# Input and weight layouts prepared on the host, with the test of the weight bits moved to VectorE

### What does this kernel compute?

```
xz = x @ W_in + b_in;  xh, z = split(xz)                 # 256 -> 2 x 512
xh = silu(causal_conv(xh, conv_w, 4 taps) + conv_b)
Bmat = (xh @ W_x + b_x)[..., 16:]                        # 16 states
delta = softplus(xh @ W_dt + b_dt)                       # 512 -> 512
A = -exp(A_log)                                          # 512 x 16
for t:  h = exp(delta[t] * A) * h + delta[t] * Bmat[t] * xh[t];  y[t] = h.sum(-1)
x = layernorm(x + ((y + xh * D) * silu(z)) @ W_out + b_out)
h = silu(x @ w1_w.T * w1_s) * (x @ w2_w.T * w2_s)        # 256 -> 1024
h = gelu(h @ h1_w.T * h1_s)                              # 1024 -> 1024
h = gelu(h @ h2_w.T * h2_s)                              # 1024 -> 1024
x = layernorm(x + h @ w3_w.T * w3_s)                     # 1024 -> 256
```

### What does the change do?

- The host lays out x a second time, by channel (x_t), and the kernel loads xT from it by one DMA for each piece and batch; the turn XT on TensorE and its copy on ScalarE are gone. x by tokens is still loaded, for the residual.
- The host lays out the small vectors as columns and the feed-forward weights as the ring takes them. The 44 turns, the rounding copies, the comparisons and the stores from SBUF are gone.
- The weights are loaded to SBUF in 22 pieces of 128x1024 words, and VectorE puts their bits together (bitwise or): 10 ahead of the first period's scans, 12 in its steps 6 to 28. Then it masks the low 12 bits, converts and sums them for the flag.
- The 24 chunks are copied from the input to the scratch tensor, DRAM to DRAM, in steps 24 to 66 of the first period, and the ring's first four are loaded at step 69. SyncE has one program and no longer waits for the flag.
- The table of Silu is loaded before the first Silu's input is there; the first B projection and what follows it stand two steps later, behind the first delta projection; the residual's first x and the late weights are loaded later.

```diff
-    ("XT", 0): -32, ... ("BR", 0): -14, ... ("XT", 1): 4,            # PE_AT
+    ... ("BR", 0): -12, ...
-    ("XT", 0): -31, ... ("B", 0): -11, ... ("XT", 1): 8,             # ACT_AT
+    ... ("B", 0): -9, ...
-    ("STORE_B", 0): -10, ("LOAD_B", 0, 0): -6, ...                   # SP_AT
+    ("LOAD_XT", 0): -36, ("LOAD_XT", 1): 5, ("STORE_B", 0): -8, ("LOAD_B", 0, 0): -6, ...
-TURN_AT = ((-28, -23, -23), (-27, -23, -23), ... (55, 56, 56))
+CHECK_AT = (-29, -29, -25, -25, -25, -25, -24, -24, -24, -24, 6, 8, 10, 12, 14, 16, 18, 20, 22, 24, 26, 28)
+RELOAD_AT = (1, 3, 5, 7, 9, 11, 13, 15, 17, 19, 21, 23)
+LATE_AT = 8
+COPY_AT = tuple(24 + 11 * c // 6 for c in range(CHUNKS))
+RING_AT = 69
...
+            def load_xT(e, b):
+                sp.dma_start(xT[:], ins["x_t"][b, bass.ds(e * P, P), :].rearrange("p (k t) -> p k t", k=KM)
+                             ).then_inc(xT_loaded, 16)
+            load_xT(0, 0)
+            sp.dma_start(w_in[:, :, 0:DI], ins["w_in"][:, :, 0:DI]).then_inc(w_x_in, 16)
+            sp.dma_start(vec[:], ins["vectors"]).then_inc(small_in, 16)
+            sp.dma_start(b_b[:], ins["b_b"]).then_inc(small_in, 16)
...
+            for i in range(2):
                 load_piece(i)
+            sp.dma_start(w_b[:], ins["w_b"]).then_inc(w_dt_in, 16)
+            sp.dma_start(w_dt[:], ins["w_dt"]).then_inc(w_dt_in, 16)
+            sp.dma_start(w_in[:, :, DI:], ins["w_in"][:, :, DI:]).then_inc(w_z_in, 16)
+            for i in range(2, STAGES):                               # STAGES = 10, before 6
+                load_piece(i)
...
+            def copy_chunk(c):
+                src = ins["w_ffn"][c] if c < CHUNKS - 4 else ins["w3"][c - CHUNKS + 4]
+                sp.dma_start(w_scratch[c][:, 0:chunk_width(c)], src).then_inc(w_copied, 16)
...
+                        e = due(p, t, SP_AT["LOAD_XT", b])
+                        if e is not None and not is_first(2 * e + b):
+                            e1, b1 = before(e, b)
+                            for key in (("PX1", b1), ("PZ0", b1), ("PZ1", b1)):
+                                wait_full(sp, e1, key)
+                                sp.sem_inc(sp_passed, 1)
+                            load_xT(e, b)
...
+                    for i in reload(p, t):
+                        sp.wait_ge(bits_put, i + 1)
+                        load_piece(i + STAGES)
+                    if isinstance(p, int):
+                        if PERIOD * p + t == LATE_AT:
+                            load_late()
+                        if PERIOD * p + t in COPY_AT:
+                            copy_chunk(COPY_AT.index(PERIOD * p + t))
+                        if PERIOD * p + t == RING_AT:
+                            sp.wait_ge(w_copied, 16 * CHUNKS)
+                            for c in range(SLOTS):
+                                load_chunk(c)
...
-            def turn_x(e, b):
-                src = wait_full(act, e, ("XT", b))
-                nc.scalar.copy(xT[:], pairs(src[:])).then_inc(freed[BANK["XT", b]], 1)
...
+                if isinstance(n, int) and n == 0 and second:          # in take_xh
+                    act.preload_act_table_set(SILU)
+                    away[0] = True
...
-            def keep_turn(t):
-                src = wait_full_once(act, t + 1)
-                if t >= KEPT:
-                    act.wait_ge(kept_stored[t % KEPT], stored_count(t - KEPT))
-                nc.scalar.copy(kept[:, t % KEPT, :], src[:]).then_inc(rounded, 1)
...
-            def turn_weights(t):
...
-                    wait_freed(pe, e, ("XT", b))                     # in project
+                    pe.wait_ge(xT_loaded, 16 * (2 * e + b) + 16)
...
-            def compare_turn(t):
...
+            def put_bits(i):
+                dve.wait_ge(staged[i % STAGES], 16 * (i // STAGES + 1))
+                if i:
+                    dve.wait_ge(bits_put, i)
+                else:
+                    dve.wait_ge(bits_ready, 1)
+                nc.vector.tensor_tensor(bits[:], bits[:], stage[:, i % STAGES, :], ALU.bitwise_or).then_inc(bits_put, 1)
...
             def sum_different():
...
+                dve.wait_ge(bits_put, PIECES)
+                nc.vector.tensor_scalar(bits[:], bits[:], 0xFFF, None, ALU.bitwise_and).then_inc(masked, 1)
+                dve.wait_ge(masked, 1)
+                nc.vector.tensor_copy(dropped[:], bits[:]).then_inc(masked, 1)
+                dve.wait_ge(masked, 2)
+                nc.vector.reduce_sum(differ_all[:], dropped[:], mybir.AxisListType.X).then_inc(counted, 1)
```

More of the change, by code:

```diff
@@ L130, with checked, reload @@
 LOOP = (OVER + 1, LAST + 1 + FIRST)
[L136 to L143, removed]
+ONCE = [(COUNT_AT[1], COUNT_BANK)]
+def checked(p, t, lag):
+    return [i for i, at in enumerate(CHECK_AT) if isinstance(p, int) and at + lag == PERIOD * p + t]
+def reload(p, t):
+    return [i for i, at in enumerate(RELOAD_AT) if isinstance(p, int) and at == PERIOD * p + t]
 def is_count(p, t, which):
     return isinstance(p, int) and COUNT_AT[which] == PERIOD * p + t
-A_AT = ACT_AT["SILU_U", 0] - 1
+A_AT = -29
 USES = sorted(BANK, key=lambda key: (PE_AT[key] % PERIOD, list(PE_AT).index(key)))
@@ L206, in build @@
 def build(nc, ins, out):
-    m_in = {k[len("L0_attn_"):]: v for k, v in ins.items() if "attn" in k}
-    f_in = {k[len("L0_ffn_"):]: v for k, v in ins.items() if "ffn" in k}
-    x = m_in["x"]
+    x = ins["x"]
     NBATCH, SEQ, DM = x.shape
[L211 to L214, removed]
+    DI, H = G * P, KH * P
+    assert (NBATCH, SEQ, DM) == (2, (LAST + 1) * T, KM * P)
+    assert tuple(ins["w_ffn"].shape) == (CHUNKS - 4, P, H) and tuple(ins["w3"].shape) == (4, P, W)
     b_scratch = nc.dram_tensor("b_scratch", (NS, T), F32).ap()
[L217 to L229, removed]
+    w_scratch = nc.dram_tensor("w_scratch", (CHUNKS, P, H), F32).ap()
+    PIECES = CHUNKS - 2
+    STAGES = 10
+    assert PIECES == len(CHECK_AT) == STAGES + len(RELOAD_AT)
     ctx = ExitStack()
@@ L242, in build @@
         w_out = sb("w_out", [P, G, DM])
-        conv_w = sb("conv_w", [P, G, NTAP])
-        rows = sb("rows", [NROWS, P])
-        vec = sb("vec", [P, NROWS])
+        vec = sb("vec", [P, sum(n for _, n in VECTORS)])
         b_b = sb("b_b", [NS, 1])
@@ L257, in build @@
         ones = sb("ones", [P, 1])
-        differ = sb("differ", [P, TURNS])
         differ_all = sb("differ_all", [P, 1])
-        at = [sum(n for _, n in ROWS[:i]) for i in range(len(ROWS) + 1)]
-        b_in, conv_b, b_dt, d_skip, s1, s2, s_h1, s_h2 = [vec[:, at[i]:at[i + 1]] for i in range(len(ROWS))]
+        at = [sum(n for _, n in VECTORS[:i]) for i in range(len(VECTORS) + 1)]
+        b_in, conv_b, b_dt, d_skip, s1, s2, s_h1, s_h2, conv_w, a_log = [
+            vec[:, at[i]:at[i + 1]] for i in range(len(VECTORS))]
+        conv_w = conv_w.rearrange("p (g t) -> p g t", g=G)
+        a_log = a_log.rearrange("p (g n) -> p g n", g=G)
         with ExitStack() as prep:
-            stage = sb("stage", [P, STAGES, H], F32, prep)
-            kept = sb("kept", [P, KEPT, W], F32R, prep)
-            junk = sb("junk", [P, 2, W], F32, prep)
+            stage = sb("stage", [P, STAGES, H], mybir.dt.int32, prep)
+            bits = sb("bits", [P, H], mybir.dt.int32, prep)
+            dropped = sb("dropped", [P, H], F32, prep)
         with ExitStack() as plain:
@@ L319, in build @@
         staged = [sem(f"staged{i}") for i in range(STAGES)]
-        rounded = sem("rounded")
-        kept_stored = [sem(f"kept_stored{i}") for i in range(KEPT)]
+        bits_ready = sem("bits_ready")
+        bits_put = sem("bits_put")
+        masked = sem("masked")
+        w_copied = sem("w_copied")
         counted = sem("counted")
         flag_ready = sem("flag_ready")
-        exact_stored = sem("exact_stored")
         a_exp = sem("a_exp")
@@ L384, in chunk_width @@
             return H if c < CHUNKS - 4 else W
[L386 to L412, removed]
         def by_flag(eng, program):
@@ L470, in _ @@
         def _(sp):
[L471 to L481, removed]
@@ new lines, in refill, with period @@
+            def refill(e, chunk):
+                at = chunk + SLOTS
+                if at < CHUNKS:
+                    load_chunk(at)
+                elif not (isinstance(e, int) and e == LAST):
+                    load_chunk(at - CHUNKS)
+            def period(p):
+                for t in range(PERIOD):
+                    for b in range(2):
+                        e = due(p, t, SP_AT["LOAD_XT", b])
[5 more added lines that the diff above has]
+                            load_xT(e, b)
+                        e = due(p, t, SP_AT["STORE_B", b])
+                        if e is not None:
+                            n = 2 * e + b
+                            for q in range(NQ):
+                                wait(sp, b_loaded[q], 16 * n)
+                                sp.sem_inc(sp_passed, 1)
+                            wait_freed(sp, e, ("BR", b))
```

(86 more changed lines are left out.)

170 lines of the change are left out of this document (54 added, 116 removed), and 13 rows, old and new, of tables (BANK, PE_AT, TURN_AT).

### What does the profiler show before the change?

The page is one execution under the profiler, slowest core; times in us unless marked ns, Lnnn a source line. Parts: engine busy times, 40 slices in busy tenths (PEclk is TensorE's granted clock), DMA queues, the critical chain, the costliest instruction groups (busy, mean ns, idle before and its releaser), DMA issues.

```text
span 2675.3 us, 49754 instructions
## 1 busy us (share of the span) xinstructions
PE 2518.2 (94%) x13747; PEld 2125.1 (79%) x13747; DVE 2199.0 (82%) x3804; ACT 2221.5 (83%) x4185; POOL 1988.4 (74%) x2185
## 2 busy tenths in 40 slices
PE   6778999999999999999999999999999999999986
PEld 5657888888878888888888888888888888887775
DVE  5999888897979889798897979889797988978631
ACT  5778889897988989898898989989898997989643
POOL 3667878778877877887787878878787887888632
PEclk8889999999999999999999999999999999999998
DMA  7542323333342333333233333323333333333232
GB/s 231 164 139 68 130 81 129 100 123 109 107 139 76 127 100 119 117 111 122 87 126 101 123 116 100 124 95 131 95 119 125 100 111 108 123 100 111 98 123 87
DMA packets 111130, 307.47 MB, mean 115 GB/s; under 512 B 12932, under 2 KB 34744, under 8 KB 110776
## 3 DMA queue, kind: packets, MB, share of 16 engines
q1 hardware_dynamic: 110776, 303.45, 34.3%
HBM read 274.57 MB, written 20.45 MB: 110 GB/s over the span
## 4 chain that ended last, share of the span: by engine, by line
PE 47%; DVE 20%; ACT 15%; issue 14%; POOL 3%; DVEq 1%; ACTq 0%; SPq 0%; POOLq 0%; DMA 0%
PE bank L1105 28%; DVE h L1371 10%; PE ysum L1138 7%; ACT decay L892 4%; PE bank L1092 3%; PE bank L1018 3%; PE bank L1069 2%; ACT L737 2%; DVE raw_a L1322 2%; PE bank L1044 2%; DVE bank L1255 1%; POOL drive L670 1%; PE bank L1030 1%; PE bank L1118 1%; DVE u L1255 1%
## 5 line engine op out<-in xcount | busy, mean ns | idle before, releaser
L1371 DVE TENSOR_TENSOR_SCAN h<-decay,state,drive 128x256 f32<-128x256 f32 x2048 | 1379.7, 731 | 185.0 <-ACT decay L892 143.9
L670 POOL TENSOR_TENSOR drive<-b_all,du 128x512 f32<-128x512 f32 x1024 | 1305.4, 1286 | 288.5 <-DVE h L1371 281.6
L892 ACT ACTIVATE decay<-delta,a_neg 128x256 f32<-128x256 f32 x2048 | 877.1, 468 | 114.2 <-DVE h L1371 81.4
L1138 PE MATMUL ysum<-ident,h 128*128 128x128 f32 x4096 | 528.4, 276 | 35.0 <-DVE h L1371 18.1
L1138 PEld LDWEIGHTS ysum<-ident,h 128*128 128x128 f32 x4096 | 476.7, 143 | 84.7 <-issue 23.4
L1105 PE MATMUL bank<-b_hi,ring 128*128 128x512 f32 x1024 | 414.5, 405 | 19.6 <-POOL b_lo L630 12.3
L630 POOL TENSOR_TENSOR a_lo<-raw_a,a_hi 128x1024 fp32r<-128x1024 f32 x128 | 305.4, 2387 | 162.8 <-ACT a_hi L858 146.0
L1105 PE MATMUL bank<-a_hi,ring 128*128 128x512 f32 x1024 | 408.0, 398 | 10.8 <-DVE u L1255 9.9
L1105 PE MATMUL bank<-b_lo,ring 128*128 128x512 f32 x1024 | 402.9, 393 | 0.0
L1105 PE MATMUL bank<-a_lo,ring 128*128 128x512 f32 x1024 | 400.7, 391 | 0.0
L1092 PE MATMUL bank<-fx,ring 128*128 128x512 f32 x1024 | 283.3, 412 | 15.9 <-DVEq L1312 6.2
(11 more groups left out here) (105 smaller groups left out, 3462.1 us busy)
## 6 DMA issues: line engine op xcount, KB each, us to landing
ring<-w_scratch SPq DMA_DIRECT2D x320, 512.0 KB, 3.3
b_all<-b_scratch SPq DMA_DIRECT2D x128, 512.0 KB, 5.3
ring<-w_scratch SPq DMA_DIRECT2D x64, 256.0 KB, 2.7
w_scratch<-kept SPq DMA_DIRECT2D x40, 256.0 KB, 4.5
x_tok<-in_L_attn_x SPq DMA_DIRECT2D x32, 256.0 KB, 4.7
stage<-in_L_ffn_h_w SPq DMA_DIRECT2D x16, 512.0 KB, 4.2
xr_old<-xr_new SPq DMA_DIRECT2D x16, 512.0 KB, 6.2
out<-xr_old SPq DMA_DIRECT2D x32, 256.0 KB, 2.3
```

Source lines behind the costliest of these rows:

```text
L670: nc.gpsimd.tensor_tensor(drive[:, j % PAIRS], b_all[:, st:st + 2, :], du[:, g:g + 1, :].broadcast_to([P, 2, T]), ALU.mult).then_inc(drive ...
L892: nc.scalar.activation(decay[decay_slot(t)][:, k], delta[:, g, :], ACT.Exp, scale=a_neg[:, g, st:st + 1]).then_inc(decay_done, 1)
L1138: mm = nc.tensor.matmul(ysum[:, g % 2, c, :], h[:, i % HS, k, c * P:(c + 1) * P], ident[:], start=(i % 8 == 0 and k == 0 and c == 0), stop ...
L1371: nc.vector.tensor_tensor_scan(h[:, i % HS, 2 * second + k, :], decay[decay_slot(t)][:, k], drive[:, j % PAIRS, k, :], state[:, b, g, st:s ...
```

### What were the times without the change?

| | before |
|---|---|
| median of 3 runs | 2674.36 us (2671.99 to 2679.16) |
| profiled execution, its own time | 2677.14 us |
| its span | 2675.3 us |
| PE busy | 2518.2 us (94%) |
| VectorE busy | 2199.0 us (82%) |
| ScalarE busy | 2221.5 us (83%) |
| GpSimd busy | 1988.4 us (74%) |
| chain that ended last | PE 47%, DVE 20%, ACT 15%, issue 14%, POOL 3% |
| moved by DMA | 307.47 MB, 115 GB/s on average |

### What was predicted before the run?

A chain of DMAs and units was taken to bound the start, VectorE the first period, TensorE the later ones. Savings of 3 + 10 + 15 = 28 us gave 2646 us, range 2626 to 2662 us.

### What happened to the run time?

Change in run time: -0.66%.

| | before | after |
|---|---|---|
| median | 2675.23 us (4 runs, 2671.99 to 2679.16) | 2657.76 us (4 runs, 2656.75 to 2660.08) |
| ratio | | 0.9934, 95% interval 0.9918 to 0.9949 |
| profiled execution, its own time | 2677.14 us | 2656.75 us |
| its span | 2675.3 us | 2655.0 us |

The changed kernel is 17.5 us faster by the medians and 20.3 us by the two spans.

The account below looks back on a forecast made before the run.

Parts of the forecast that it names:

- 3 us before the scans: Start of the kernel: turns and copies of x and small vectors and a late table load go; scans 3 us earlier.
- 10 us in the first period: First period: comparisons and weight turns go, bitwise ors come in on VectorE; together 10 us less.
- 15 us in the loop: Later periods: turns of x leave TensorE and copies leave ScalarE; 15 us less over fifteen periods.
- 6 net and 4 from waits: First period: VectorE nets 6 us from comparisons out and ors in; TensorE's turns and their bank waits add 4 us.
- I had counted 25: First period: 44 comparisons of 673 ns go, some seven ran before the scans; about 25 us leave VectorE.
- my 1.3 us: First period, VectorE: each of twelve bitwise ors estimated at 1.3 us, 16 us in all if no faster.
- my 3 us: First period, VectorE: mask, conversion and sum of the weight bits estimated at about 3 us.
- 15 of 18 us: Loop: 1.2 us a period at full pass-through, 18 us over fifteen; 15 counted, as chains through VectorE or ScalarE keep part.
- The rival that I named: First period and loop: DRAM copies and piece loads delay B's loads and ring, xT loads arrive late; 2690 us, slower 0.03.

### Why was the prediction right in direction and range, and too large in its sum?

The change made the kernel 17.5 us faster by the medians, 2675.23 to 2657.76 us, and 20.3 us by the two profiled spans. The prediction was faster, 2646 us, 28 us less: 3 us before the scans, 10 us in the first period, 15 us in the loop. Measured in the traces are 5.4, 7.6 and 9 us, with 2 us given back between the last two. That the start gave 2.4 us more than forecast and the first period 2.4 us less is luck in the sum.

**Main cause, shown.** Most of the gain comes in the first 185 us, from the weight side of the change: the end of the first period's work (the conversion of the first feed-forward input) moved from 184.4 to 171.4 us, by 13.0 us, of a span that got 20.3 us shorter. The x part alone, built into the kernel before, moved that point by 1.8 us and the kernel's time by nothing that can be measured (ratio 0.9992, 0.9981 to 1.0003); with B's move as well the ratio was 0.9994 (0.9984 to 1.0004). So the measured gain needs the rest: weights laid out by the host, no turns, copies and comparisons of them, one program for SyncE. The other side was seen too: with the turns and copies of x put back into the changed kernel, that point stood at 172.07 us, 12.4 us earlier than before. The small vectors, the early table of Silu and the later loads came with the weights in all these kernels, and what each of them gives was not separated; the weight side alone was not built on the kernel before.

**Before the scans: right, and too small.** Forecast 3 us, measured 5.4 us (first scan at 42.19, now 36.80 us). The x part alone gave 1.4 us of it. The store of B's rows went at 31.88 us before, behind a wait for a weight turn in SyncE's order, though the rows were there at 26.6 us; now it goes at 27.28 us. That wait was not in my sum. It is not the whole of it: GpSimd had stood idle for 1.70 us for B's load when its first drive began at 40.74 us, and now it has none; the other 3.5 us of the 5.24 us came since the first delta, which the drive needs as well, was ready 3.7 us earlier (its last instruction began at 37.00, now 33.31 us).

**The first period is bound by VectorE: right.** With the twelve bitwise ors of the weight bits in the first period left out, some 16 us of VectorE's time (12 at 1.15 us, and 2 us more for the two long ones), that point came 14.1 us earlier and the kernel took 16.4 us less (2641.36 us). The term was 10 us, 6 net and 4 from waits; measured are 7.6 us, 3.1 of them less busy time (133.35 to 130.23 us) and 4.5 less idle time. The comparisons were worth less than their durations: in the timeline the next scan starts about 0.6 us after a comparison of 0.67 us began, since the instructions overlap at their ends, so the 37 of this stretch held VectorE for 22 us where I had counted 25. The ors were sized well: 1.15 us from one to the next instruction against my 1.3 us, but 2.1 and 2.2 us for the two that began while a drive of GpSimd had a microsecond left; mask, conversion and sum held VectorE for 4.3 us (155.38 to 159.68 us) against my 3 us. The Trainium skill, page "SBUF — State Buffer", section "Who interferes with whom", says that a VectorE instruction with two SBUF inputs contends with a GpSimd instruction that reads SBUF. The trace agrees: the two ors took 2.15 and 2.29 us where 1.23 us is usual, and GpSimd's copy of four columns took 1.18 us when it began under an or and 0.18 us otherwise.

**Not in the prediction: 2 us of it given back.** When the first feed-forward layer began, TensorE ran eight matmuls in 3.78 us at a granted clock of 0.50, where the kernel before ran them in 2.12 us at full clock, which had come back 0.2 us ahead of them. The gain shrank from 13.0 to 11.0 us. Without the twelve ors they took 2.13 us, and the gain of that run over the changed kernel grew from 14.1 to 16.8 us. In both kernels the clock fell in an idle stretch of TensorE, and what differs is when it came back. Eight of the eleven kernels have the slow eight matmuls, the kernel before with B's move alone among them, so they can't be laid to the weights; what sets the moment was not tried.

**The loop: the mechanism held in part, the size was wrong.** This is the term that was furthest off. I let 15 of 18 us through, since TensorE was 197.05 of 200 us busy. The period went from 157.2 to 156.5 us, 9 us in all. The 18 us were too much already: I had added up the durations of the turns' matmuls, 1.2 us a period, but they overlap with their neighbours, and TensorE's busy time fell by 0.99 us a period. Of these 0.30 us became idle time, while the waits for VectorE's scans grew by 0.44 us, and 0.68 us arrived. By the marks that GpSimd's copies of the state set, 0.6 us a period went between steps 10 and 12, behind the turn of x in step 4, and 0.2 us net in steps 48 to 63, where B's projection had moved; no other place changed by more than 0.1 us net. Three runs bear on it:
- ScalarE's copies cost nothing as work: put back alone, at 608 ns each and with nothing waiting for them, the kernel took 2656.58 us, with the period unchanged.
- Of TensorE's two turns a period only one stands on the path. With two sets of four transposes put back the period grew by 0.55 us in the traced execution (0.36 us by the medians of two runs on one chip, 2661.93 and 2656.58 us), nearly all of it between steps 10 and 12, behind the set in step 4; the set in step 36 moved nothing. A busy share of 98% did not mean that each microsecond of TensorE's counts; that a wait at another step took up the rest is argued from the longer waits for scans, and was not followed to its step.
- The new loads of xT cost nothing: without them the kernel took 2657.73 us.

B's move, which the prediction put into the start only, has a share in the loop: put back, the median period grows by 0.3 us, and on the kernel before it takes 0.2 us off, each time in steps 48 to 63. The traces agree on it; no run's time shows it.

**What stays open.** The x part and B's move together bring the median period of the kernel before to 156.8 us, as the changed kernel has it, but not its mean: the wait of TensorE at the loop's jump was 2.3 us there, 1.5 us in both the kernel before and the changed one, and 3.0 us with the turns of x put back into the changed kernel (2687.96 us). It makes a difference as large as the loop's whole gain, and it hides the price of anything that is put in or taken out of the loop. The blocks of one instruction queue go with it: TensorE goes on 1.5 to 1.8 us after a single block has come. For the 3.0 us two blocks came side by side at each jump, twelve more in all (147 against 135); for the 2.3 us the number is that of the kernel before, 137, but at seven of eleven jumps two of them fell together, and there the wait was 2.3 to 3.2 us. Why they fall together was not found.

The rival that I named, copies from DRAM to DRAM and late loads making the kernel slower, did not come: the start got faster and the loads of xT were free.

### What carries over to other kernels?

Size a removal stage by stage, and in a saturated loop step by step: a turn in one step was worth some 0.6 us in the traces and the same turn 32 steps away nothing, on an engine that was 98% busy over the loop. One-time work in a pipeline's first pass, where another engine is the limit, can be worth more than work in every pass: twelve ors on VectorE cost 16.4 us, while two turns and two copies in each of sixteen periods, taken out of the kernel before, changed nothing that its time shows. When one part is undone to price it, look first at the wait behind the loop's jump: it can move by more than the part is worth.

### What did the runs show of the hardware?

- At the jump of a loop whose code holds one whole period, TensorE stood still for 0.9 to 2.5 us a period in most kernels, 1.3 to 3.2 us and 2.7 to 3.7 us in two, and ScalarE for 2.6 us on average after and 2.8 us before ("issue"), with nothing in the engines' rows to wait for. The blocks of an instruction queue show what it was for TensorE: in the kernels before and after it went on 1.5 to 1.8 us after the end of the block at the jump, whether the wait was 0.9 or 2.3 us.
- A bitwise or of two tiles of 128x1024 int32 words took 1.19 to 1.23 us, and 2.15 and 2.29 us where a drive of GpSimd had 1.1 and 1.2 us left as it began; GpSimd's drives and copies that began under an or took 0.8 to 1.0 us longer than otherwise. A bitwise and with a constant took 0.67 to 1.54 us in five kernels, the longer the more of a drive was still to come, and a conversion to float32 1.79 us, each time begun right behind a drive of 1.26 us.
- The granted clock fell to 0.50 while TensorE stood idle (201.1 to 205.9 us in the kernel after) and stayed there while the engine was 6.18 us busy in 7 us; eight matmuls took 3.78 us at it and 2.12 us at full clock.
